# Fp16 products for a third pass's mixer, float32 last layers in its last two blocks, and a reordered second pass

**Profiler page.** The page is one execution under the profiler, slowest core; times in us unless marked ns, Lnnn a source line. Parts: engine busy times, 40 slices in busy tenths (PEclk is TensorE's granted clock), DMA queues, the critical chain, the costliest instruction groups (busy, mean ns, idle before and its releaser), DMA issues.

```text
span 1067.3 us, 19825 instructions
## 1 busy us (share of the span) xinstructions
PE 993.9 (93%) x5902; PEld 530.3 (50%) x5902; DVE 732.2 (69%) x1673; ACT 598.7 (56%) x925; POOL 254.5 (24%) x363
## 2 busy tenths in 40 slices
PE   4789999999887999999999999989999999999986
PEld 1334444444344646555555656554555555555553
DVE  4778788777446586868787886655755746646477
ACT  4565666665446364737374654422764845737467
POOL 0421222212111424353534434140001010010000
PEclk9989999999999999999999999999999999999989
DMA  9999999999699394949486674817476575574300
GB/s 369 415 417 378 402 387 391 392 393 386 259 402 404 115 335 170 359 169 364 172 311 224 247 286 147 308 67 236 154 232 202 177 250 167 199 248 152 129 11 11
DMA packets 75561, 278.54 MB, mean 261 GB/s; under 512 B 8448, under 2 KB 8448, under 8 KB 75136
## 3 DMA queue, kind: packets, MB, share of 16 engines
q1 hardware_dynamic: 74304, 270.57, 69.0%
q10 hardware_dynamic: 576, 5.38, 1.2%
q0 software_dynamic: 640, 2.10, 0.5%
HBM read 208.80 MB, written 69.21 MB: 260 GB/s over the span
## 4 chain that ended last, share of the span: by engine, by line
PE 59%; ACT 14%; issue 9%; DVE 8%; DMA 8%; POOL 1%; SPq 0%; DVEq 0%; ACTq 0%; POOLq 0%
PE acc_ps L393 31%; PE b_ps L393 24%; DMA ring<-adj_dram 8%; ACT wide L1063 3%; ACT union L1061 3%; DVE x L1540 3%; ACT union L1069 1%; PE tr_ps L393 1%; ACT wide L1071 1%; DVE union L1523 1%; DVE halves L330 1%; PE b_ps L593 1%; ACT L979 1%; DVE stats L1107 1%; ACT halves L322 1%
## 5 line engine op out<-in xcount | busy, mean ns | idle before, releaser
L393 PE MATMUL acc_ps<-ring,feat 128*128 128x512 f16 x768 | 183.0, 381 | 3.5 <-DVE feat L1326 2.6
L330 DVE TENSOR_TENSOR halves<-ring,halves 128x1024 f16<-128x1024 f32 x128 | 151.8, 1219 | 50.1 <-ACT halves L322 49.6
L322 ACT ACTIVATE halves<-ring 128x1024 f16<-128x1024 f32 x128 | 131.2, 1050 | 61.0 <-DMA ring<-adj_dram 35.2
L393 PEld LDWEIGHTS acc_ps<-ring,feat 128*128 128x128 f16 x768 | 73.8, 99 | 87.3 <-issue 14.7
L393 PE MATMUL acc_ps<-halves,feat 128*128 128x512 f16 x384 | 93.1, 395 | 23.5 <-DVE halves L330 15.2
L330 DVE TENSOR_TENSOR union<-ring,union 128x1024 f16<-128x1024 f32 x64 | 87.2, 1381 | 28.0 <-ACT union L322 27.9
L393 PE MATMUL acc_ps<-halves,sup 128*128 128x512 f16 x384 | 91.8, 383 | 5.6 <-DVE halves L330 2.9
L393 PE MATMUL acc_ps<-union,feat 128*128 128x512 f16 x384 | 88.4, 379 | 0.8 <-DVE union L330 0.8
L393 PE MATMUL acc_ps<-ring,sup 128*128 128x512 f16 x384 | 89.0, 379 | 0.0
L256 POOL TENSOR_TENSOR spare<-neg_half 128x1 f32<-128x1 f32 x72 | 41.8, 581 | 185.0 <-DVE deg L1218 123.1
L1604 POOL TENSOR_TENSOR rstd<-var,neg_half 128x4 f32<-128x4 f32 x24 | 31.8, 1327 | 203.9 <-DVE var L1115 203.9
(11 more groups left out here) (220 smaller groups left out, 1779.9 us busy)
## 6 DMA issues: line engine op xcount, KB each, us to landing
ring<-adj_dram SPq DMA_DIRECT2D x192, 512.0 KB, 6.8
ring<-saved_halves SPq DMA_DIRECT2D x192, 512.0 KB, 5.1
saved_halves<-halves SPq DMA_DIRECT2D x96, 512.0 KB, 6.5
saved_halves<-union SPq DMA_DIRECT2D x32, 512.0 KB, 6.5
side<-x_dram SPq DMA_DIRECT2D x4, 512.0 KB, 6.4
out_dram<-x POOLq DMA_DIRECT2D x8, 256.0 KB, 3.9
x<-x_dram ACTq DMA_DIRECT2D x1, 1792.0 KB, 14.6
par<-par_dram ACTq DMA_DIRECT2D x1, 1666.5 KB, 9.4
```

The lines of the kernel that those rows point to most:

```text
L322: nc.scalar.activation(buffer(ph, q)[:, 0], ring[:, q % SLOTS], ACT.Copy).then_inc(hi_done, 1)
L330: dve.tensor_tensor(buffer(ph, q)[:, 1], ring[:, q % SLOTS], buffer(ph, q)[:, 0], ALU.subtract).then_inc(lo_done, 1)
L393: return nc.tensor.matmul(o, l, r, start=start, stop=stop, **k)
```

**Starting point.**

| What | us |
|---|---|
| Median of three runs (1065.77 to 1068.18) | 1067.6 |
| The profiled execution, its own time | 1069.34 |
| Its span in the trace | 1067.3 |
| TensorE busy (93% of the span) | 993.9 |
| VectorE, ScalarE, GpSimd busy | 732.2, 598.7, 254.5 |
| TensorE busy of each 100 us from 800 to 1000 | 98.50, 98.26 |
| TensorE busy of 1030 to 1068 (38 us), granted clock 0.82 | 25.75 |
| TensorE idle in front of the transposed sums (L623), 300 to 720 | 4.6 |

**Computes.**

```python
x = x + _L0_gnn_ref(_layernorm(x), adj, W, b)                # first pass: normalised adjacency @ (x W^T + b)
x = x + _L0_ffn_ref(_layernorm(x)[None], ...)[0]             # Mamba-2 block: projection, convolution, chunked scan
x = x + _L1_gnn_ref(_layernorm(x), x2, adj, adj, ...)        # two graph convolutions with 3-layer mixers, merged
x = x + _L1_ffn_ref(_layernorm(x)[None], ...)[0]             # 8 experts of 3 layers, weighted by a softmax gate

def _cxin_conv(x, a, eps, W, b):
    ax = a @ x
    h = ax + (1.0 + eps[0]) * ax
    for i in range(3):
        h = jax.nn.relu(h @ W[i].T + b[i])                   # the mixer
    return h

def _L1_ffn_ref(x, ...):
    w = jax.nn.softmax(jnp.mean(x, axis=0) @ Wr + br, axis=-1)
    h = jax.nn.relu(_bn(jnp.einsum('bfd,edh->bfeh', x, W1) + b1, g1, be1, m1, v1))
    h = jax.nn.relu(_bn(jnp.einsum('bfeh,ehk->bfek', h, W2) + b2, g2, be2, m2, v2))
    y = jnp.einsum('bfeh,ehd->bfed', h, Wo) + bo             # the experts' last layer
    return jnp.einsum('bfed,fe->bfd', y, w)
```

**Change tried.** The mixer of the third pass reads fp16 high and low parts of its weights (split once by `split_mixer`) and of its inputs (ScalarE writes the high part ahead of the float32 value, `inputs_lo` subtracts for the low part); the third of the three products waits for the low part on its own. The strips beside it stand as 2, 2, 1, 1 and 3 instead of 1, 1, 1, 1 and 4, and the expert steps hold one strip fewer. In the last two blocks (`exact`) the experts' last layer is a float32 matmul of the float32 hidden tile with the float32 weights, so neither its high nor its low part is made.

In the second pass, `chunk_scores` waits for the decays behind the products that build the decay matrix instead of ahead of them; the cumulative sums and chunk ends go to bank `b2` instead of `b5`; the output projections alternate between `tr_ps` and `b2`; two of them stand behind the block's last strips instead of one (at the seam the order stays); the second block has three strips in front of its normalisation transposes instead of two; at the seam VectorE adds a tile and takes its sums ahead of normalising the tile before it. Not shown: names of semaphores that are shared, the bank of the reads that follow the sums, the argument `exact` and the last mixer's low parts between the expert steps.

```diff
...
 KEEP = (4, 5, 8)
-EXPERT_FRONT = (2, 2, 2)
-EXPERT_FILL = (0, 1, 1, 0, 1, 0, 1, 1, 0, 1, 0, 0)
+EXPERT_FRONT = (2, 2, 1)
+EXPERT_FILL = (0, 1, 1, 0, 1, 0, 1, 0, 1, 0, 0, 0)
 LATE = {12: G, 13: 12, 14: 13}
...
                     ins.then_inc(split_used if split else adj_used, 1)
+
+            def mixer_layer(bk, name, l, lo_done_at):
+
+                w, src = mlp16[name][:, :, l * D:(l + 1) * D], mix16[l]
+                mm(bk[:], w[:, 0], src[:, 0], start=True, stop=False)
+                mm(bk[:], w[:, 1], src[:, 0], start=False, stop=False)
+                wait(pe, mix_lo, lo_done_at)
+                return mm(bk[:], w[:, 0], src[:, 1], start=False, stop=True)
...
                 wait(pe, p1["ee"], n)
-                wait(pe, p1["dec"], a + 1)
-                wait(pe, p1["dece"], 2 * a + 2)
                 wait(pe, p1["rows"], 3 * a + 3)
...
                 wait(pe, p1["m"], n)
+                wait(pe, p1["dec"], a + 1)
+                wait(pe, p1["dece"], 2 * a + 2)
                 mm(b2[:, 0:P], bs[:, cc], cs[:, cc]).then_inc(p1["gt_ps"], 1)
...
-            def chunk_project(a, c):
+            def chunk_project(b, a, c):
                 n = C * a + c
                 wait(pe, p1["yT"], n + 1)
-                wait(pe, p1["x2"], n)
+                wait(pe, p1["x2"], n - 1)
+                if c % 2:
+                    wait(pe, p1["m"], C * b)
+                bk = (tr_ps, b2)[c % 2]
                 for k in range(2):
-                    ins = mm(tr_ps[:, 0:D], y_t[c % 2][:, k * P:(k + 1) * P], w_ol[:, k, :], start=(k == 0), stop=(k == 1))
+                    ins = mm(bk[:, 0:D], y_t[c % 2][:, k * P:(k + 1) * P], w_ol[:, k, :], start=(k == 0), stop=(k == 1))
                 ins.then_inc(p1["o_ps"], 1)
...
                         nc.tensor.transpose(b7[:, c * P:(c + 1) * P], z_t[:, c * P:(c + 1) * P], ident).then_inc(p1["zt_ps"], 1)
-                norm_fill = 2 if isinstance(b, int) and b == 1 else 5
+                norm_fill = 3 if isinstance(b, int) and b == 1 else 5
                 fill(0, norm_fill)
...
                     wait(pe, p1["da"], b)
-                    mm(b5[:, CH:2 * CH], tri[:], da[:]).then_inc(p1["cums_ps"], 1)
+                    wait(pe, p1["xbc"], 3 * a + 2)
+                    mm(b2[:, CH:2 * CH], tri[:], da[:]).then_inc(p1["cums_ps"], 1)
                 fill(8, 9)
                 if before:
                     wait(pe, p1["cols"], b)
                     acum = cols[:, 0, :, :].rearrange("p c h -> p (c h)")
-                    mm(b5[:, 2 * CH:3 * CH], pc("last"), acum).then_inc(p1["end_ps"], 1)
+                    mm(b2[:, 2 * CH:3 * CH], pc("last"), acum).then_inc(p1["end_ps"], 1)
                     nc.tensor.transpose(b5[0:CH, P:2 * P], acum, ident).then_inc(p1["rowT_ps"], 1)
...
                     chunk_turn(a, 1)
-                    chunk_project(a, 0)
+                    chunk_project(b, a, 0)
                     chunk_outputs(a, 3)
                     chunk_turn(a, 2)
-                    chunk_project(a, 1)
+                    chunk_project(b, a, 1)
                 fill(13, 14)
                 if before:
                     chunk_turn(a, 3)
-                    chunk_project(a, 2)
+                    if seam:
+                        chunk_project(b, a, 2)
                 fill(14, G)
                 if before:
-                    chunk_project(a, 3)
-
-            pe.wait_ge(w_split, 3)
+                    if not seam:
+                        chunk_project(b, a, 2)
+                    chunk_project(b, a, 3)
+
+            pe.wait_ge(w_split, 6)
             iter1(1, True, True)
...
-            def expert_out(a, e):
+            def expert_out(a, e, exact):
                 n = E * a + e
-                wait(pe, p2["h2_lo"], n + 1)
                 wait(pe, p2["acc"], C * (n - 1))
                 bk = (b2, b7)[e % 2]
+                if exact:
+                    wait(pe, p2["h2"], n + 1)
+                    for c in range(C):
+                        ins = mm(bk[:, c * D:(c + 1) * D], h2_32[e % 3][:, c * P:(c + 1) * P], experts_stage[:, 2 * E + e, :])
+                    ins.then_inc(p2["wo_ps"], 1)
+                    return
+                wait(pe, p2["h2_lo"], n + 1)
                 hid16, w = h2_16[e % 3], experts16[:, 2 * E + e]
...
                 if l == 0:
-                    wait(pe, p2["z_sb"], a + 1)
                     wait(pe, p2["acc"], C * (E * a - 1)) if bk is b2 else wait(pe, p2["gb"], a)
                 wait(pe, p2["h"], 3 * a + l)
-                mm(bk[:], pc("mlp1_w", l * D, (l + 1) * D), z_t[:] if l == 0 else hid[l - 1][:]).then_inc(p2["mlp_ps"], 1)
+                wait(pe, mix_hi, 3 * a + l + 1)
+                mixer_layer(bk, "mlp1_w", l, 3 * a + l + 1).then_inc(p2["mlp_ps"], 1)
...
-                fill(1)
-                for l in range(3):
+                fill(2)
+                for l, n in enumerate((2, 1, 1)):
                     mixer(a, l, b2)
-                    fill(1)
+                    fill(n)
                 mixed(a)
-                fill(4)
+                fill(3)
                 if isinstance(b, int) and b == 1:
...
                 wait_block_used(act, 2, a)
+                wait(act, mix_lo, 3 * a)
+                A(z_t[:], acc_ps[:], ACT.Identity, scale=gain[:, 0:1]).then_inc(p2["z_sb"], 1)
                 wait(act, p2["mlp_ps"], 3 * a)
-                A(z_t[:], acc_ps[:], ACT.Identity, scale=gain[:, 0:1]).then_inc(p2["z_sb"], 1)
+                wait(act, p2["z_sb"], a + 1)
+                A(mix16[0][:, 0], z_t[:], ACT.Copy).then_inc(mix_hi, 1)
             def layer(a, l, bk):
                 wait(act, p2["mlp_ps"], 3 * a + l + 1)
                 if l == 2:
                     wait(act, p2["mg_ps"], a)
+                else:
+                    A(mix16[l + 1][:, 0], bk[:], ACT.Relu, bias=pc("mlp1_b", l, l + 1)).then_inc(mix_hi, 1)
                 A(hid[l][:], bk[:], ACT.Relu, bias=pc("mlp1_b", l, l + 1)).then_inc(p2["h"], 1)
...
                     wait(act, p2["wo_ps"], n - 2)
+                    if exact:
+                        A(h2_32[k % 3], src, ACT.Relu, scale=bn_s[:, E + k:E + k + 1], bias=bn_f[:, E + k:E + k + 1]).then_inc(p2["h2"], 1)
+                        return
                     A(h2_16[k % 3][:, 0], src, ACT.Relu, scale=bn_s[:, E + k:E + k + 1], bias=bn_f[:, E + k:E + k + 1]).then_inc(p2["h2_hi"], 1)
...
                 V.tensor_tensor(w16[:, 1], w_stage, w16[:, 0], ALU.subtract).then_inc(w_split, 1)
+                split_mixer("mlp1_w", 3)
+
+            def split_mixer(name, done):
+
+                stage = wide[:, 4, 0:3 * D]
+                V.tensor_copy(stage, pc(name)).then_inc(w_split, 1)
+                dve.wait_ge(w_split, done + 1)
+                V.tensor_copy(mlp16[name][:, 0], stage).then_inc(w_split, 1)
+                dve.wait_ge(w_split, done + 2)
+                V.tensor_tensor(mlp16[name][:, 1], stage, mlp16[name][:, 0], ALU.subtract).then_inc(w_split, 1)
...
                         wait(dve, p1["x1b"], a + 1)
-                        if seam and c:
-                            tile_apply(c - 1)
-                        V.scalar_tensor_tensor(out=x[:, t0 + c, :], in0=tr_ps[:, 0:D], scalar=rms[:, c:c + 1], in1=x[:, t0 + c, :],
-                                               op0=ALU.mult, op1=ALU.add).then_inc(p1["x2"], 1)
+                        V.scalar_tensor_tensor(out=x[:, t0 + c, :], in0=(tr_ps, b2)[c % 2][:, 0:D], scalar=rms[:, c:c + 1],
+                                               in1=x[:, t0 + c, :], op0=ALU.mult, op1=ALU.add).then_inc(p1["x2"], 1)
                         if seam:
                             tile_sums(c)
+                            if c == C - 1:
+                                tile_lo(0)
+                            if c:
+                                tile_apply(c - 1)
                     if step < AHEAD:
...
             iter1(NB, (2, 0), (2, 1))
-            for c in range(C - 1):
-                tile_lo(c)
+            tile_lo(1)
             tile_apply(C - 1)
-            tile_lo(C - 1)
+            tile_lo(2)
+            tile_lo(3)
+
+            def inputs_lo(a, l):
+
+                wait(dve, mix_hi, 3 * a + l + 1)
+                if l == 0:
+                    wait(dve, p2["z_sb"], a + 1)
+                else:
+                    wait(dve, p2["h"], 3 * a + l)
+                V.tensor_tensor(mix16[l][:, 1], z_t[:] if l == 0 else hid[l - 1][:], mix16[l][:, 0], ALU.subtract).then_inc(mix_lo, 1)
...
                 a = b - 1
+                for l in range(3):
+                    inputs_lo(a, l)
                 mixed(a)
...
                         turned_lo(b)
-                    experts(a, step)
+                    experts(a, step, last)
+                    if last and 3 <= step < 6:
+                        inputs_lo(b, step - 3)
                     if last and step == 8:
...
```

(43 more changed lines are left out.)

**Outcome.** Run time stayed within half a per cent, up by 0.3%.

The changed kernel took 1070.1 us (median; the one before 1067.6 us on the same chip). The ratio of the two kernels is 1.003, 95% interval 1.0019 to 1.0041: slower, by 0.2 to 0.4%, where the prediction had 1064 us.

A forecast was written before the change was run, and what follows sets the result against it. TensorE was taken to bound the third pass, hardly waiting outside the tail. Third pass +14.5 us, second pass about -9 and tail about -9 summed to -3.5 us, about 1064 us; range 1054 to 1073.

The forecast's parts named there:

- The second pass: Second pass: shorter waits for decays and transposed sums, projections' second bank and new seam order together give about -9 us.
- the tail: Tail: float32 last layers remove the 3.10 us low-part wait, -4 us; last block's three ScalarE passes an expert, -5 us.
- The mechanism of the third pass: Third pass: strips moved from places where they hid waits show those waits again; net +14.5 us.
- Products in place of a float32 layer: Third-pass mixer: three fp16 products hold TensorE about 0.65 us, not 0.86; three layers give back 0.65 a block.
- Three strips behind the merge in place of four: Third pass, after the merge: three strips, about 3.9 us, uncover about 1.2 us of wait for normalised rows.
- One strip fewer between the expert steps: Expert stage, paced by ScalarE and VectorE: one strip fewer shortens nothing; its 1.3 us turn up earlier in the block.
- The third layer's low part: Third-pass mixer: about 2.4 us of ScalarE and VectorE passes behind one strip and two products; about 0.6 us wait.
- the ends of the pass: Third pass: net about +2.2 us in each of six blocks, +1.2 in the seventh.
- the two waits: Second pass: most of 4.4 us for decays recovered, about 2.5 us of the transposed-sums wait hidden by two projections.
- the seam: Second pass: projections' second bank and new seam order recover most of 2.2 us; later normalisation perhaps 1 us less.
- The fear that its waits would move to the next producer: Second pass: waits merely move to the next producer, giving only -3 us.
- Its own slower case: Whole kernel: second pass gives only -3 us while third pays in full, about 1070 us; chance of slower 0.30.

**Why the prediction was wrong.**

The main cause: the changed third pass costs 18.0 us from its first to its last sums (285.6 to 303.6 us), where 14.5 were forecast, and the first pass costs 2 to 4 us, where nothing was. The second pass and the tail together gave what was forecast of them: with the third pass's mixer, its weight split and its strips alone put back the kernel took 1049.0 us, 17.8 us under the kernel before, against a forecast of 18 (9 for each). (Numbers of after are from its first trace, of a run of 1067.7 us, or, where it says so, from a later one, of a run of 1070.7 us; its median is 1070.1.)

**The mechanism of the third pass was right, its size too small.** The forecast said that strips moved from places where they hid a wait would show that wait, net +2.2 us a block and +14.5 us in all. Blocks in the middle went from 42.58 to 45.11 us, +2.53. The terms, forecast and measured:

- Products in place of a float32 layer: -0.65 us a block; 0.65 us held in place of 0.86, three times: as forecast. One fp16 product is thus about 0.215 us and the float32 layer four of them. The Trainium skill, in "FP8 and Floating Point Precision", TensorE Precision Notes, counts four passes for true FP32; the trace agrees.
- Three strips behind the merge in place of four: 1.2 of the strip's 1.29 us were to come back as a wait. The stretch became 0.05 us shorter (5.62 to 5.57 us), so 1.24 came back; the wait itself is 1.03 us. With one strip moved back there from the head of the mixer, blocks are 44.24 us apart and the wait is gone.
- One strip fewer between the expert steps: forecast to save nothing there and to cost its 1.3 us elsewhere. The last two experts' products took 3.91 us in place of 3.95, waiting 0.76 and 0.80 us for low parts. Moving one strip back there from the head of the mixer took 0.9 us off the block, although it adds 1.3 us of work to those steps, because ScalarE and VectorE pace them.
- The third layer's low part: 0.6 us forecast, 0.61 measured.

Each term held within 0.1 us. Together the forecast's terms make +2.45 us a block; its +2.2 is a slip of the addition, worth 1.5 us over six blocks.

What the forecast did not have are the ends of the pass: the first block took 3.2 us more (41.65 to 44.86), where it wrote 2.2, and the seventh 1.9 (31.11 to 33.04), where it wrote 1.2. In the first block TensorE waits 1.35 us for the first low part, which stands in VectorE's list behind the split of the experts' weights (its long subtraction ends at 716.1 us, the low part starts at 717.25):

```profile
712.76 3.36 DVE L1643 TENSOR_TENSOR par<-sup,par 128x3072 f16<-128x3072 f32 x1
...
718.00 0.39 PE L398 MATMUL b_ps<-xbc,par 128*128 128x512 f16 x1 [1.35 <-DVE xbc L1520]
```

In the seventh block the normalised rows were late by 0.68 us before and are by 1.97 now, 1.29 us more: the strip taken away comes back whole, where other blocks had 0.05 us to spare. There VectorE writes the rows while GpSimd adds the other half of the merge, in both kernels (first row before, the others after):

```profile
995.49 0.66 PE L416 MATMUL tr_ps<-par,xhat 128*128 128x128 f32 x4 [0.68 <-DVE xhat L1120]
...
1000.54 2.21 DVE L1154 TENSOR_SCALAR xhat<-x,mv,rstd 128x128 f32<-128x128 f32 x4 [1.15 <-POOL rstd L1663]
1000.64 1.25 POOL L1795 TENSOR_TENSOR x<-x,side 128x512 f32<-128x512 f32 x1
...
1002.80 0.66 PE L429 MATMUL tr_ps<-par,xhat 128*128 128x128 f32 x4 [1.97 <-DVE xhat L1154]
```

Alone the same four instructions take 1.12 us (at 865.36). Beside GpSimd's, one of the four takes 1.44 us and the others 0.33 each. The Trainium skill, in "GPSIMD Engine Reference", Specifications, says that GpSimd shares its SBUF interfaces with VectorE, and names contention with VectorE instructions in a two-port mode or with two SBUF inputs; the trace agrees on the contention, 2.21 against 1.12 us, and does not show the instruction's mode.

**The fp16 mixer is a loss of its own.** With the new products and every strip in its old place the kernel took 1062.6 us and the blocks were 43.71 us apart, 1.1 us more than with float32 layers there (42.62), so of the 18 us of the third pass about 9 are the mixer's and 9 the moved strips'. A layer gives TensorE 0.21 us back and lengthens the chain to the next layer by a ScalarE and a VectorE pass, 0.7 us each, which one strip of 1.29 us no longer covers. The strips were moved to cover it, and cost 1.4 us more elsewhere: each was already covering something.

**The first pass was left out of the sum.** The split of the mixer's weights, done once, is 1.3 us of VectorE in front of the copy of the column sums, for which TensorE already waited (timeline of VectorE, after):

```profile
93.69 0.35 DVE L1240 COPY wide<-par 128x384 f32<-128x384 f32 x1
94.08 0.36 DVE L1242 CAST par<-wide 128x384 f16<-128x384 f32 x1
94.47 0.56 DVE L1244 TENSOR_TENSOR par<-wide,par 128x384 f16<-128x384 f32 x1
94.95 0.68 DVE L1256 COPY colsum<-b_ps 128x512 f32<-128x512 f32 x1
```

The wait for that copy is 2.9 us, and 1.7 before the change and where the split is left out with the mixer. Behind the longer wait TensorE's clock fell to the lower of its two levels (from 98 to 100 us it is 0.50, 1.2 of 2.4 GHz). From 96 to 103 us the granted clock was 1.00 in the two traces without the split and 0.51 to 0.76 in all six with it (busy of each engine, granted clock, DMA share, GB/s; before, after, and after in the later trace):

```profile
96.00:103.00 7.00, 7.00 (x44) 3.80 (x44) 4.98 (x14) 4.58 (x5) 2.84 (x6) 1.00 0.90 331
```

```profile
96.00:103.00 7.00, 7.00 (x38) 3.20 (x31) 3.77 (x5) 2.58 (x3) 1.98 (x6) 0.76 0.72 263
```

```profile
96.00:103.00 7.00, 6.24 (x23) 3.19 (x24) 3.13 (x5) 1.45 (x2) 1.98 (x6) 0.51 0.74 265
```

So the work behind that wait, up to the next strip's column sums, took 6.8 us (8.0 in the later trace) in place of 5.1: the split costs 1.3 us of wait, and 1.7 to 2.9 of lost clock went with it. The length of the wait alone does not decide that: one of 2.9 us at 321.7 us in the kernel before left the clock at 1.00. From the first to the third sums it is 70.3 us against 68.3 (72.8 in the later trace).

**The second pass gave more than forecast in the traces.** Forecast -9 us, measured -13.6 to -14.1. Six blocks came 1.0 us nearer each (295.7 to 289.5 us for all six), about what the two waits were sized at, and the seam gave 4.1 us (55.83 to 51.70; forecast about 3). The first block gave 3.4 us (58.23 to 54.83 in the later trace), which was not in the sum; about 2.6 of it is clock that the traced run of before lost there (last section), and says nothing of the change. No run changed one of these steps alone, so what each gave is read from the traces only. The fear that its waits would move to the next producer, named as the strongest way to a slower kernel, was wrong.

**The tail gave a little less.** Forecast -9 us, measured -7.4: 3.6 up to the last block's first expert (26.5 to 22.9 us behind the last sums; forecast 4), 3.8 from there to the end (forecast 5). The wait of 3.10 us for a low part is gone, but one of 1.69 us for an earlier expert's sums stands in its place; the granted clock from 1030 to 1040 us is 1.00 in place of 0.52.

**The sum.** Near its median the changed kernel's later trace is 4.4 - 13.6 + 18.0 - 7.4 = +1.4 us against the trace of before. That trace of before lies 1.7 us over its median and the later one 0.6 us over its own; together +2.5 us, the measured difference of the medians. The forecast of -3.5 us added three terms of 9 to 14.5 us with opposite signs and left a fourth out, and errors of 1.6 to 4.6 us in each decided its sign. Its own slower case, about 1070 us, was met by luck: it had the second pass give only 3 us. Seven further runs of the changed kernel on another chip had a median 5.5 us over the kernel before, and what makes its longest runs (1072 to 1075 us) longer than those traced stays open; lost clock in the third pass's waits is not what the three traces show, all with 45.11 us a block at a granted clock of 1.0.

**What to carry to other kernels.**

Where an engine is full because filler work was placed to cover every wait, a shorter instruction with a longer chain behind it can be a loss (here 1.1 us a block): price it by the chain to its next use, not by the engine's time. Before taking a filler from a place, find in the timeline when what it covers is ready; where that was 0.1 us before the end of the filler, nearly the whole filler (1.24 of 1.29 us) came back as a wait. Price work that is done only once, too: 1.3 us of it stood in front of a wait and cost 3 to 4 us. And judge parts of a mixed change by stages of the trace: here 18 us of gain stood beside some 20 us of loss in a difference of 2.5.

**What the runs showed of the hardware that was not expected.**

A short stretch of lost clock came and went between executions of nearly the same code. In the second pass's first block the granted clock of 345 to 380 us was 0.91 before the change, 1.00 in the later trace of the changed kernel, and 0.90 in the run with one strip back behind the third pass's merge, whose second pass is the changed one; the block took 58.2, 54.8 and 57.4 us. The rows are of these three in turn (busy of each engine, granted clock, DMA share, GB/s):

```profile
345.00:380.00 35.00, 33.64 (x181) 20.30 (x182) 19.23 (x49) 13.59 (x31) 15.71 (x25) 0.91 0.46 158
```

```profile
345.00:380.00 35.00, 32.36 (x188) 19.84 (x187) 21.71 (x52) 18.27 (x37) 14.92 (x25) 1.00 0.57 201
```

```profile
345.00:380.00 35.00, 33.17 (x178) 20.11 (x177) 19.19 (x46) 16.90 (x34) 13.77 (x24) 0.90 0.50 180
```

In the first and the third the clock stood at 0.50 or 0.51, the lower of its two levels (1.2 of 2.4 GHz), for some 5 us from 345 and from 350 us. In front of that TensorE had waited 2.0 and 1.8 us for ScalarE, but it waited 1.9 us at the same place in the second, and the clock stayed; what decides it stays open. The other five traces with the changed second pass fit: the block took 55.5 us in the two with a clock of 0.95 and 0.96 in this stretch, and 54.7 to 55.0 in the three with 1.00.

So most of that block's 3.4 us, about 2.6, is clock kept rather than a wait removed, and a single pair of traces can be off by that much.
